# Identity products in TensorE's waits, and expert up-projections from high and low parts, in a two-layer decoder

**Trace summary.** How to read it: one execution, slowest core, us unless ns; L and a number is a source line. 1 busy time by engine, 2 the same in 40 slices (tenths; PEclk the granted TensorE clock), 3 DMA queues, 4 the chain that set the end, 5 groups by cost and what they waited for, 6 DMA issues and landing times. The chain is left out here.

```text
span 4264.6 us, 71858 instructions
## 1 busy us (share of the span) xinstructions
PE 4034.6 (95%) x26436; PEld 2145.7 (50%) x26436; DVE 2708.3 (64%) x3398; ACT 1815.7 (43%) x2105; POOL 2786.1 (65%) x1342
## 2 busy tenths in 40 slices
PE   7999799999999999999999998899799999999989
PEld 3444355555545545555555545533355554555547
DVE  5666867667676676766767743378667666676542
ACT  3444244444444444444444443246344444444433
POOL 4667087878887787877878891000078878878940
PEclk9999799999999999999999998869899999999989
DMA  1000000000000000000000001100000000000001
GB/s 36 7 6 2 5 2 2 2 2 2 3 2 3 2 2 2 2 3 2 2 1 1 2 1 28 35 1 1 5 2 2 2 2 2 2 1 2 1 13 33
DMA packets 25454, 23.92 MB, mean 6 GB/s; under 512 B 6321, under 2 KB 19106, under 8 KB 25122
## 3 DMA queue, kind: packets, MB, share of 16 engines
q1 hardware_dynamic: 23666, 17.05, 1.4%
q10 hardware_dynamic: 1456, 2.46, 0.2%
HBM read 18.97 MB, written 0.52 MB: 5 GB/s over the span
## 5 line engine op out<-in xcount | busy, mean ns | idle before, releaser
L421 POOL TENSOR_TENSOR c_SUM<-c_SUM,c_PR 128x896 f32<-128x896 f32 (+2 forms) x1170 | 2449.0, 2093 | 463.2 <-ACT c_PR L492 371.4
L588 DVE TENSOR_REDUCE c_MX<-c_XB 128x2 f32<-128x1024 f32 (+2 forms) x1156 | 1391.6, 1204 | 858.5 <-PE c_XB L788 858.3
L492 ACT ACTIVATE c_PR<-c_S 128x1024 f32<-128x1024 f32 (+1 forms) x1224 | 1195.1, 1023 | 1622.9 <-PE c_S L823 1547.2
L841 PE MATMUL c_O<-c_PR,c_V 128*64 128x512 f32 (+1 forms) x4896 | 1179.6, 600 | 0.0
L841 PEld LDWEIGHTS c_O<-c_PR,c_V 128*64 128x64 f32 (+1 forms) x4896 | 317.2, 136 | 540.8 <-issue 418.4
L823 PE MATMUL c_S<-c_SH,c_ONE 64*128 64x512 f32 x2448 | 490.8, 395 | 0.0
L788 PE MATMUL c_XB<-c_KHM,c_QH 64*128 64x512 f32 x1632 | 373.2, 452 | 29.1 <-DVE c_MX L588 20.6
L788 PEld LDWEIGHTS c_XB<-c_KHM,c_QH 64*128 64x128 f32 x1632 | 157.2, 188 | 389.3 <-DVE c_MX L588 211.7
L823 PE MATMUL c_S<-c_QH,c_KHM 64*128 64x512 f32 x1728 | 352.4, 403 | 0.3 <-DVE c_SH L578 0.3
L823 PE MATMUL c_S<-c_QL,c_KHM 64*128 64x512 f32 x1728 | 349.6, 398 | 0.0
L823 PE MATMUL c_S<-c_QH,c_KLM 64*128 64x512 f32 x1728 | 347.6, 397 | 0.0
(11 more groups left out here) (298 smaller groups left out, 4569.4 us busy)
## 6 DMA issues: line engine op xcount, KB each, us to landing
f_W<-in_L_w SPq DMA_DIRECT2D x34, 256.0 KB, 2.7
CTX<-in_ctx ACTq DMA_DIRECT2D x12, 192.0 KB, 4.4
c_WQ<-in_L_xattn_Wq SPq DMA_DIRECT2D x12, 64.0 KB, 1.8
c_WO<-in_L_xattn_Wo SPq DMA_DIRECT2D x12, 64.0 KB, 1.8
c_WK<-in_L_xattn_Wk SPq DMA_DIRECT2D x12, 48.0 KB, 1.7
c_WV<-in_L_xattn_Wv SPq DMA_DIRECT2D x12, 48.0 KB, 1.7
X<-in_x SPq DMA_DIRECT2D x1, 512.0 KB, 6.7
a_WQ<-in_L_attn_Wq SPq DMA_DIRECT2D x8, 64.0 KB, 1.9
```

The source lines that it names most:

```text
L421: pool.tensor_tensor(out[0:kp], out[0:kp], tile[0:kp], ALU.add).then_inc(summed, 1)
L492: act.activation(PR[0:kp, u % BUFS, :, :].rearrange("p h q -> p (h q)"), S[u % 2][0:kp, :], ACT.Exp)\
L588: dve.tensor_reduce(MX[:, q:q + tiles, :, column], bank[:].rearrange("p (h k) -> p h k", h=2) [:, :, 0:tiles * m].rearrange("p h (q k) -> ...
L841: last = pe.matmul(O[ROWS[h], :], V[pair.par][0:kp, t, ROWS[h]], PR[0:kp, u % BUFS, h, :], start=t == 0, stop=t == TILES - 1)
```

**Old kernel.**

| what | value |
|---|---|
| time, median of 3 (lowest, highest) | 4264.62 us (4262.81, 4272.31) |
| profiled execution: time, span | 4266.36 us, 4264.6 us |
| mean granted TensorE clock | 0.965 |
| busy: TensorE, VectorE, ScalarE, GpSimd | 95%, 64%, 43%, 65% |
| granted clock about 0.50, in the 4 us slices of the trace looked at | 40 to 44, about 434 to 470, 518 to 525, 2580 to 2600, 2618 to 2624, 2736 to 2749, 2760 to 2838, 3009 to 3046, 4110 to 4136, 4154 to 4162 us |
| normalizations of the stages: first transpose | 19.2, 440.4, 2588.1, 2740.9, about 3017, 4118.5 and 4126.3 us |

**Computes.**

```python
x = x + L0_attn(layernorm(x))           # 16 heads of 64, 1024 tokens
x = x + L0_xattn(layernorm(x), ctx)     # 16 heads of 64, 6404 context rows of width 96
x = x + L0_ffn(layernorm(x))            # gate, top 2 of 8 experts, one shared MLP
x = x + L1_attn(layernorm(x))           # 16 heads of 8, rotary
x = x + L1_xattn(layernorm(x), ctx)     # 8 heads of 64
x = x + L1_ffn(layernorm(x))            # top 2 of 8 experts, each with its own affine
return x

# L0_ffn, all experts for all tokens (S = 1024, D = 128, I = 512):
h = gelu(einsum('bsd,edi->bsei', x, ew1) + eb1)
all_outputs = einsum('bsei,eid->bsed', h, ew2) + eb2
moe_out = einsum('bse,bsed->bsd', weights_E, all_outputs)
return x + mlp(x, sh_w1, sh_b1, sh_w2, sh_b2) + moe_out

# L1_ffn:
normed = xhat[None] * gamma[:, None] + beta[:, None]
h = relu(einsum('end,edf->enf', normed, W1) + b1[:, None])
out = einsum('enf,efd->end', h, W2) + b2[:, None] + xf[None]
y = einsum('ne,end->nd', cw, out)
```

**Modification.**

`keep_busy` issues products of the identity with itself into a PSUM bank that is not in use at that time; nothing reads them. They stand after the first K projection of an attention lead, around the four output products at the end of an attention, before the transposes of each normalization (14), and in the lead of the small attention (8, then 2 in each of 16 units, then 6). In the expert stages the up-projections from the third expert on are sums of three F32R products: high weights with high rows, low weights with high rows, high weights with low rows. ScalarE copies the high parts, VectorE subtracts them for the low parts; in the first expert stage the rows are split once, in the second for each expert.

```diff
--- before.py
+++ after.py
@@ -18,6 +18,12 @@
 HALF = 512
 CHUNK = 512
 E = 64
+
+
+def keep_busy(pe, bank, ident, times):
+
+    for _ in range(times):
+        pe.matmul(bank[:, 0:P], ident[:], ident[:], start=True, stop=True)
 
 
 class Schedule:
@@ -847,6 +853,8 @@
                 for kind, job in LEAD:
                     if kind == "side":
                         side(None, job, False)
+                        if job == ("K", 0):
+                            keep_busy(pe, XB, ident, 5)
                     elif kind == "V":
                         if job:
                             pe.wait_ge(v_taken, job)
@@ -899,7 +907,10 @@
                     pe.wait_ge(reduced, plan.reduced_at_end(pairs - 1))
                 denominators(1, True).then_inc(side_done, 1)
                 pe.wait_ge(wo_in, 16 * pairs)
+                keep_busy(pe, XB, ident, 5)
                 for t in range(4):
+                    if t:
+                        keep_busy(pe, XB, ident, 3)
                     pe.wait_ge(normal, 2 * pairs + t)
                     in_columns(last_bank(t), OT[:, t * P:(t + 1) * P], WO[:]).then_inc(side_done, 1)
 
@@ -967,6 +978,9 @@
 
             @block.tensor
             def _(pe):
+                if load is not None:
+                    pe.wait_ge(sems.loaded, 16 * len(load))
+                keep_busy(pe, T[1], ident, 14)
                 for t in range(NT):
                     pe.wait_ge(sems.normed, NT * k + t + 1)
                     last = pe.transpose(T[t // 4][:, t % 4 * P:(t % 4 + 1) * P], XH[:, t, :], ident[:])
@@ -1172,8 +1186,11 @@
                     pe.wait_ge(split, 3 + half)
                     pe.wait_ge(turned, 15 + half)
                     pick(QUERIES, 0, half, S[0][:, halves(half)]).then_inc(picked, 1)
+                pe.wait_ge(packed, 2)
+                keep_busy(pe, O, ident, 8)
                 pe.wait_ge(packed, 4)
                 for i in range(UNITS // 2):
+                    keep_busy(pe, O, ident, 2)
                     if i >= 3:
                         pe.wait_ge(lead_free, i - 2)
                     else:
@@ -1181,6 +1198,7 @@
                     for h in range(2):
                         last = scores((S[1], XB, S[0])[i % 3][:, halves(h)], *unit(2 * i + h))
                     last.then_inc(lead_done, 1)
+                keep_busy(pe, O, ident, 6)
                 pe.wait_ge(lead_free, UNITS // 2)
                 side(("M", 0))
                 for k in range(AHEAD):
@@ -1400,6 +1418,9 @@
         B1 = [sb(f"B1{i}", [P, KF]) for i in range(2)]
         AFF = [sb(f"AFF{i}", [P, 2]) for i in range(2)]
         XE = [sb(f"XE{i}", [P, N]) for i in range(2)] if normed is not None else [XT, XT]
+        W1H, W1L = [[sb(f"W1{part}{i}", [P, F], F32R) for i in range(2)] for part in "HL"]
+        several = 2 if normed is not None else 1
+        XEH, XEL = [[sb(f"XE{part}{i}", [P, N], F32R) for i in range(several)] for part in "HL"]
         H = [sb(f"H{i}", [P, KF, N]) for i in range(2)]
         WE = [sb(f"WE{i}", [P, NT]) for i in range(2)]
         ACC = sb("ACC", [P, NT, D])
@@ -1416,6 +1437,7 @@
         w2_in = [sem(f"w2_in{i}") for i in range(2)]
         up_done, h_done, dn_done, acc_done, xe_done, x_done = [
             sem(n) for n in ("up_done", "h_done", "dn_done", "acc_done", "xe_done", "x_done")]
+        x_high, x_low, w_high, w_low = [sem(n) for n in ("x_high", "x_low", "w_high", "w_low")]
         PER_W = 16 * (3 if normed is not None else 2)
 
         def loop(eng, body):
@@ -1425,6 +1447,10 @@
                 body(2 * it + 1, 1, it)
             for e in range((count - 2) // 2 * 2, count - 2):
                 body(e, e % 2, e // 2)
+
+        def parts(e, par):
+
+            return (XEH[par], XEL[par], e - 1) if normed is not None else (XEH[0], XEL[0], 1)
 
         def load_up(sp, e, par):
             sp.dma_start(W1[par][:], dram["w1"][e, :, :]).then_inc(w1_in[par], 16)
@@ -1472,18 +1498,27 @@
                     last = pe.matmul(DN[3][:, t * G:(t + 1) * G], XT[:, t * P:(t + 1) * P], GW[:], start=True, stop=True)
                 last.then_inc(logits, 1)
                 def up(e, par, ep):
-                    pe.wait_ge(w1_in[par], PER_W * (ep + 1))
-                    if normed is not None:
-                        pe.wait_ge(xe_done, e + 1)
+                    plain = isinstance(e, int) and e < 2
+                    if plain:
+                        pe.wait_ge(w1_in[par], PER_W * (ep + 1))
+                        if normed is not None:
+                            pe.wait_ge(xe_done, e + 1)
+                        terms = [(W1[par], XE[par])]
+                    else:
+                        xh, xl, made = parts(e, par)
+                        pe.wait_ge(w_low, e - 1)
+                        pe.wait_ge(x_low, made)
+                        terms = [(W1H[par], xh), (W1L[par], xh), (W1H[par], xl)]
                     for k in range(KF):
                         for half in range(2):
                             j = 2 * k + half
                             if not (isinstance(e, int) and e == 0 and j < 4):
 
                                 pe.wait_ge(h_done, 8 * e + j - 3)
-                            pe.matmul(UP[j % 4][:], W1[par][:, k * P:(k + 1) * P],
-                                      XE[par][:, half * 512:(half + 1) * 512], start=True, stop=True)\
-                              .then_inc(up_done, 1)
+                            for i, (stat, rows) in enumerate(terms):
+                                last = pe.matmul(UP[j % 4][:], stat[:, k * P:(k + 1) * P],
+                                                 rows[:, half * 512:(half + 1) * 512], start=i == 0, stop=i == len(terms) - 1)
+                            last.then_inc(up_done, 1)
 
                 def down(e, par, ep):
                     pe.wait_ge(h_done, 8 * e + 8)
@@ -1543,7 +1578,29 @@
                 hidden(1, 1, 0)
                 act.wait_ge(turned, 1)
                 act.activation(WT[0:count, 512:1024], DN[3][0:count, :], ACT.Copy).then_inc(wt, 1)
-                loop(act, lambda e, par, ep: hidden(e + 2, par, ep + 1))
+
+                def high_rows(e, par):
+                    xh, _, _ = parts(e, par)
+                    if normed is not None:
+                        act.wait_ge(xe_done, e + 1)
+                        act.wait_ge(up_done, 8 * e - 8)
+                    act.activation(xh[:], XE[par][:], ACT.Copy).then_inc(x_high, 1)
+
+                def high_weights(e, par, ep):
+                    act.wait_ge(w1_in[par], PER_W * (ep + 1))
+                    act.wait_ge(up_done, 8 * e - 8)
+                    act.activation(W1H[par][:], W1[par][:], ACT.Copy).then_inc(w_high, 1)
+
+                if normed is None:
+                    high_rows(2, 0)
+
+                def body(e, par, ep):
+                    if normed is not None:
+                        high_rows(e + 2, par)
+                    high_weights(e + 2, par, ep + 1)
+                    hidden(e + 2, par, ep + 1)
+
+                loop(act, body)
 
             @block.vector
             def _(dve):
@@ -1653,9 +1710,23 @@
                                                             WE[par][:, t:t + 1], ACC[:, t, :], ALU.mult, ALU.add)
                         last.then_inc(acc_done, 1)
 
+                def low_rows(e, par):
+                    xh, xl, made = parts(e, par)
+                    dve.wait_ge(x_high, made)
+                    dve.tensor_tensor(xl[:], XE[par][:], xh[:].bitcast(F32), ALU.subtract).then_inc(x_low, 1)
+
+                def low_weights(e, par):
+                    dve.wait_ge(w_high, e - 1)
+                    dve.tensor_tensor(W1L[par][:], W1[par][:], W1H[par][:].bitcast(F32), ALU.subtract).then_inc(w_low, 1)
+
+                if normed is None:
+                    low_rows(2, 0)
+
                 def body(e, par, ep):
                     if normed is not None:
                         affine(e + 2, par, ep + 1)
+                        low_rows(e + 2, par)
+                    low_weights(e + 2, par)
                     add(e, par, ep)
 
                 loop(dve, body)
```

**After the run.** The edit saved 1.0% of the run time.

The changed kernel takes 4220.69 us (median of 4, 4215.92 to 4227.08) against 4268.47 us (median of 4, 4262.81 to 4273.66): ratio 0.9896, 95% interval 0.9877 to 0.9915. That is 48 us less by these medians and 44 us less by the ratio; against the 4264.62 us of the three executions shown ahead of the change it is also 44 us. Later executions beside other kernels gave a ratio of 0.9899 (0.9881 to 0.9918). The profiled execution was the slowest of its four: 4227.08 us, span 4225.3 us, mean granted clock 0.981 (before 0.965).

A forecast was written before the change was run, and what follows sets the result against it. Where the change acts, TensorE was taken as waiting or slow at half clock. Terms 21 + 3 + 12 + 10 + 2 + 16 = 64 us, 56 us taken: 4208 us, range 4188 to 4238 us.

The forecast's parts named there:

- the up-projections: In the expert stages, 24 products of 512 columns take 5.6 us instead of 6.87 us: 16 us for 13 experts.
- the small attention: At full clock 53 us of its TensorE-bound loop take 32 us, about 21 us less; projections and transposes give 3 us.
- the leads of the cross attentions: Transposes, two first projections and about four chunks run slow in both cross attentions: some 6 us each to gain.
- the starts of the expert stages: Transposes, gate products and first up-projections of the two stages run at half clock: some 5 us each to gain.

**Why the prediction was right in its total, and wrong in two of its terms.**

The prediction was 4208 us with a range of 4188 to 4238 us, a gain of some 56 us. Its sum was 64 us: 16 us from the up-projections and 48 us from a clock held at its full level, of which 24 us in the small attention, 12 us in the leads of the cross attentions, 10 us at the starts of the expert stages and 2 us in the first attention; 8 us were taken off for waits that stay uncovered. Measured were 4220.69 us, 44 to 48 us less than before, depending on the executions of the kernel before that are taken. The two terms that failed are the small attention and the starts of the expert stages.

**Right in part by luck.** That the time lies inside the range does not show that the sum was right. In two pairs of profiles the changed kernel was 39.3 and 32.6 us shorter. Of these, 16.2 and 8.5 us are in the loops of the cross attentions, which no term of the sum names and where it isn't settled whether the change or chance did it. Without them the gain in the profiles is 23 to 24 us, which taken off 4264.62 us gives about 4241 us, 3 us outside the range; as both profiled executions of the changed kernel were 6 to 8 us slower than the median of their runs, the median would have stood near the upper end of the range. So a term that was missing made up for part of the small attention's 24 us, which did not come.

**Main cause.** The surest and largest single part of the gain is the cheaper up-projection: 5.46 us instead of 6.87 us on the chain that ends last, for 13 of 17 experts, 18.3 us. The copies and subtractions for the parts fit beside the 7.14 us of down-projections: with the up-projections changed alone, the two stages, with seven and six such experts, were 10.4 and 8.2 us shorter, where 7 and 6 times 1.41 us are 9.9 and 8.5 us. The rest goes with less time in which TensorE runs at half clock. The profile before has about 300 us of it, the one after about 159 us, and the identity products alone lowered the time by 23 us (ratio 0.9947, 0.9928 to 0.9965). With the up-projections alone the kernel took 35 us less (0.9919, 0.99 to 0.9938). The two, 58 us together, are more than the 44 us of the whole, and 17 us of those 35 are not in the up-projections: in that profile the small attention's loop was 11 us shorter by an early return of the clock, with code that was not changed. Where the rest of the 58 us goes is not shown.

**The up-projections: right.** An expert's 24 products of 512 columns were forecast at 5.6 us, from a step of 0.23 us, and took 5.46 us: 18.3 us where 16 us were forecast. Most of the difference is rounding, as 24 steps of 0.23 us are 5.52 us, which gives 17.6 us.

**The small attention, the step that failed.** The forecast was 24 us: 21 us in the loop, because TensorE limits it while the clock is low, and 3 us in the projections and transposes ahead of it. The price was about right: over the eight profiles of this loop, 217.2 us go with 23 us low and 234.0 us with 70 us low, 0.35 us per us (forecast: 21 of 53 us, 0.40). What failed is the step from "the products fill the wait" to "the clock is held in the loop". The products stand in the lead, and the clock fell 1.5 us before the loop's first exponential and came back 70 us after it. Filling the wait between lead and loop as well moved the fall 10 us later, counted from the lead's start, to 2 us behind the last added product; the clock then stayed low for 55 us all the same, and the kernel took 4219.08 us. In the changed kernel the loop took 234.0 us in both profiles, against 228.5 and 231.7 us in those of before. The lead was 1.7 us longer, because eight and two products, in part at half clock, stand in front of its first scores (3.94 us):

```profile
2735.48 3.94 PE L26 MATMUL a_O<-ident 128*128 128x128 f32 x20
```

Its projections ahead of them ran at half clock as before (the first four instructions take 3.75 us in both). So the term was -24 us in the forecast and +4 to +7 us in the profiles. Without these products the kernel took 4219.68 us, the same within the intervals.

**The leads of the cross attentions: right in kind, a little too large.** 12 us were forecast, 7 to 9 us were measured: 84.95 us each before, 80.3 to 82.5 us after. Once the clock is up VectorE sets their pace (busy for 71.8 of the 80.5 us in the changed kernel, TensorE for 62.4 us), so the clock buys little. With 80 us low the lead took 90.7 us, with 10 us low 78.1 us: 0.18 us per us. At the ends the output tiles wait for three products each, which adds 0.8 us per cross attention.

**The starts of the expert stages: 10 us forecast, 3 to 4 us measured.** That is what the stages gained beyond the 18.3 us of the up-projections in the two pairs of profiles. Time at half clock in the two stages fell from 55 to 29 us, which was worth only that much. The step that failed is again the one from products ahead of a stage to a clock held through its start: in the first of the two the clock was low from 2578 to 2585 us, under the gate products and the first up-projections, after a wait of 0.94 us between two blocks in which nothing was put. With the identity products alone the two stages took 0.9 and 2.6 us less.

**The loops of the cross attentions: not in the sum.** They took 16.2 us less in the first pair of profiles and 7.2 plus 5.2 us less in the mean of two pairs, with the same instructions. At the boundary of two halves TensorE waits for VectorE, and behind it the clock sometimes falls for some microseconds. In the eight profiles all 61 falls inside these loops begin 5.0 to 8.3 us after the product that transposes the next half's negated maxima (`c_NM`, the first line below); the loops have 22 such boundaries per profile, and between 3 and 12 of them had a fall. In the kernel before, second cross attention, that product with its wait of 1.27 us, and what follows:

```profile
3354.79 0.63 PE L766 MATMUL c_SIDE<-ident,c_NM 128*128 128x128 f32 x4 [1.27 <-DVE c_NM L628]
3356.00:3360.00 4.00, 3.67 (x26) 1.99 (x24) 3.38 (x5) 1.96 (x2) 0.15 (x1) 1.00 0.00 0
3360.00:3364.00 4.00, 3.68 (x20) 2.51 (x18) 2.35 (x3) 1.39 (x2) 1.93 (x1) 0.64 0.00 0
3364.00:3368.00 4.00, 4.00 (x26) 2.00 (x24) 1.90 (x2) 1.26 (x2) 3.55 (x2) 0.94 0.00 0
```

and in the changed kernel the same boundary, with the same wait and no fall:

```profile
3334.17 0.63 PE L772 MATMUL c_SIDE<-ident,c_NM 128*128 128x128 f32 x4 [1.27 <-DVE c_NM L634]
3332.00:3336.00 4.00, 2.73 (x14) 0.90 (x14) 3.12 (x7) 0.94 (x1) 3.15 (x2) 1.00 0.01 4
3336.00:3340.00 4.00, 3.59 (x24) 1.72 (x22) 3.40 (x3) 1.99 (x3) 0.77 (x1) 1.00 0.00 0
3340.00:3344.00 4.00, 3.76 (x26) 2.29 (x28) 2.89 (x4) 2.51 (x3) 2.52 (x2) 1.00 0.00 0
```

A microsecond at half clock costs 0.46 us here (1006.7 us with 18.4 us low, 998.3 us with 0.4 us low). Whether the change makes these falls rarer or only had fewer of them by chance is not settled. The second cross attention's loop had 18.3 to 18.5 us low, from falls behind the same five of its seven boundaries, in the two profiles of before, with the up-projections alone, and also in the full change without the products in the small attention's lead; it had 0.2 to 12 us in the other four. The first one's loop had 7 to 14 us in both profiles of the changed kernel and with the products alone, but 27 us in two others that run the same instructions up to there.

**What the clock is worth.** The Trainium skill, page "TensorE: Matmul & The Clock Gate", section "Terms", puts the penalty at the throttled time times the missing share of the clock, so half of it. The runs nearly agree in the loops of the cross attentions (0.46) and disagree elsewhere: 0.35 in the small attention's loop, where at full clock TensorE's weight loads still wait 61.7 of 150 us for VectorE's maxima (2840 to 2990 us of the changed kernel), and 0.18 in the leads, where VectorE sets the pace. Over the whole kernel 140 us less at half clock went with 21 us less time outside the up-projections (39.3 - 18.3 us), 0.15 us per us. The same page says, in its section "What's actually happening", that the activity monitor runs free of the kernel, so that the point of a change varies between executions of one kernel; the two profiles of the kernel before are in line with that where they have 58 and 68 us low in the same loop and 32 and 18 us in another, while in the leads and in the second cross attention's loop they don't differ.

**Left open.** Why the clock came back 13 us into the small attention's loop in two profiles and 52 to 70 us into it in the others. In the four profiles without products in that lead, the clock fell 20.8 and 21.0 us after the lead's start where it came back early, and 21.3 and 21.5 us after it where it came back late, so a difference of well under a microsecond at the fall goes with 38 to 49 us at the return; with just the change's products it fell 1.5 to 1.6 us before the loop's first exponential and came back 70 us into it, all three times. So the moment of the fall may decide, and the products only by moving it, but no run sets that moment alone. All three profiles with just the change's products in that lead are of the late kind, but so are the two of before, which have none. The times do not follow either: with an early return in its profile, the kernel without those products is no faster than the full change, whose unprofiled executions of 4216 us show a clock of 0.983 and 0.985 against 0.981 in the profiled one.

**What to carry to other kernels.**

Splitting a plain 32-bit product into three F32R products pays where the product lies on the critical path and the splitting does not: here 5.46 us for 6.87 us per expert. Before idle TensorE is filled to hold its clock, look which engine sets the pace in the stretch that follows, price it there, and check that the clock is still up in that stretch with the filler in place: filling the wait ahead did nothing here for a loop whose own first steps lost the clock again. And where the clock falls at some boundaries and not at others, several profiles of the same kernel are needed before a stage's gain is credited to a change, since loops that were not changed differed here by up to 14 us.

**What the runs showed of the hardware that was not expected.**

A loop can sit at half clock for 50 to 70 us with TensorE shown 92 to 100% busy (3.66 to 4.00 us in slices of 4 us, at 150 matmuls in 40 us), and run at the full clock for the rest of its 234 us with the same steps, TensorE shown 92% busy (137.9 us from 2840 to 2990 us of the changed kernel). What ends the low stretch was not found: the return came 13, 52, 62 and 70 us after the first exponential in kernels with the same loop. In the long loops of the cross attentions the clock fell only behind a boundary of two halves, 5.0 to 8.3 us after the product that transposes the next maxima, in 61 of the 176 boundaries of eight profiles.
